# Graph kernel on one core: one-hots of the grouping stage laid out chunk by chunk, ranks summed over 25 matmuls, group places in hundreds

**Trace summary.** The page is one execution under the profiler, slowest core; times in us unless marked ns, Lnnn a source line. Parts: engine busy times, 40 slices in busy tenths (PEclk is TensorE's granted clock), DMA queues, the critical chain, the costliest instruction groups (busy, mean ns, idle before and its releaser), DMA issues.

```text
span 14141.4 us, 239248 instructions
## 1 busy us (share of the span) xinstructions
PE 6081.8 (43%) x74518; PEld 4739.1 (34%) x74519; DVE 9349.9 (66%) x10636; ACT 2416.0 (17%) x6205; POOL 5998.1 (42%) x6123
## 2 busy tenths in 40 slices
PE   0555555552015655555555656567622222222222
PEld 0333333331004455445544544453222222222221
DVE  4888888888019888988998998897333333333333
ACT  0000000000006611661265126511100000000000
POOL 6000000000767700770176027500377777777776
PEclk9655555555555599559855985697555555555555
DMA  3111111100017787778777877786311011101101
GB/s 110 59 36 36 36 36 36 36 24 13 4 35 258 262 289 244 264 256 304 247 263 263 301 244 262 268 301 222 134 7 7 7 7 7 7 7 7 7 7 8
DMA packets 624438, 1740.66 MB, mean 123 GB/s; under 512 B 189896, under 2 KB 308642, under 8 KB 624130
## 3 DMA queue, kind: packets, MB, share of 16 engines
q1 hardware_dynamic: 344112, 1242.46, 26.9%
q0 software_dynamic: 266464, 496.67, 11.5%
q10 hardware_dynamic: 13810, 0.91, 0.1%
HBM read 1089.71 MB, written 649.56 MB: 123 GB/s over the span
## 4 chain that ended last, share of the span: by engine, by line
DVE 28%; POOL 20%; PE 17%; issue 15%; DMA 14%; DVEq 3%; ACT 2%; SPq 0%; ACTq 0%; POOLq 0%
POOL arena L759 15%; DVE arena L1149 7%; DMA edge_feature_rows<-arena,staged_to 7%; PE ps L1517 5%; DVE arena L965 4%; POOL group_records L723 3%; DMA arena<-group_source_rows 3%; PE ps L1420 3%; DMA arena<-node_relation_table,arena 3%; DVE arena L964 2%; PE ps L1429 2%; DVEq L1161 2%; DVE arena L1138 2%; ACT arena L1324 2%; PE ps L1412 2%
## 5 line engine op out<-in xcount | busy, mean ns | idle before, releaser
L759 POOL DMA_INDIRECT arena<-node_relation_table,arena x3180 | 3015.3, 948 | 1964.2 <-issue 1964.2
L1138 DVE TENSOR_SCALAR arena<-arena,pcol 128x3968 bf16<-128x3968 uint8 x572 | 2485.1, 4345 | 277.9 <-DMA arena<-group_source_rows 138.9
L747 POOL DMA_INDIRECT edge_feature_rows<-arena,staged_to x2288 | 2207.0, 965 | 816.7 <-issue 499.5
L1570 PE MATMUL ps<-arena 128*128 128x32 bf16 x19080 | 927.9, 194 | 3070.8 <-issue 2484.4
L1502 PE MATMUL ps<-arena 128*128 x18304 | 1698.4, 273 | 1212.2 <-ACT arena L1324 821.5
L1149 DVE TENSOR_TENSOR arena<-iota_h,block_dst 128x4096 bf16<-128x4096 bf16 x888 | 2031.7, 2288 | 131.3 <-issue 98.6
L1570 PEld LDWEIGHTS ps<-arena 128*128 128x128 bf16 x19080 | 838.5, 108 | 3160.9 <-issue 3158.0
L1502 PEld LDWEIGHTS ps<-arena 128*128 128x128 bf16 x18304 | 1371.7, 134 | 1539.3 <-issue 1533.5
L1517 PE MATMUL ps<-arena 128*128 128x98 bf16 x28416 | 1443.8, 208 | 1019.5 <-DVE arena L1149 933.0
L1324 ACT CAST arena<-ps 128x784 bf16<-128x784 f32 x2288 | 1843.0, 817 | 0.3
L1243 DVE COPY arena<-arena 128x15 int32 x212 | 39.6, 187 | 2684.9 <-DMA arena<-node_relation_table,arena 2684.9
(11 more groups left out here) (269 smaller groups left out, 6685.4 us busy)
## 6 DMA issues: line engine op xcount, KB each, us to landing
arena<-edge_feature_rows SPq DMA_DIRECT2D x888, 784.0 KB, 4.6
arena<-group_source_rows SPq DMA_DIRECT2D x572, 512.0 KB
edge_feature_rows<-zero_row SPq DMA_DIRECT2D x25, 3920.0 KB, 13.5
node_relation_table<-arena SPq DMA_DIRECT2D x98, 765.0 KB, 3.5
arena<-node_relation_table,arena POOLq DMA_INDIRECT x3180, 2.4
edge_feature_rows<-arena,staged_to POOLq DMA_INDIRECT x2288
arena<-in_edge_attr SPq DMA_DIRECT2D x25, 1000.0 KB, 6.4
group_records<-arena POOLq DMA_INDIRECT x500, 2.1
```

The costliest lines, as they stand in the source:

```text
L747: pool.indirect_dma_start(edge_rows, bass.IndirectOffsetOnAxis(ap=staged_to[:, par, j:j + 1], axis=0), got[:, par, j, :], None).then_inc(s ...
L759: pool.indirect_dma_start(rows2[:, h, u, :], None, tab2, bass.IndirectOffsetOnAxis(ap=staged[:, h, u:u + 1], axis=0)).then_inc(s_rows[h], 16)
L1138: v.tensor_scalar(oh_src[:, par, 0:most, 0:P], rows[:, 0:most, :], pcol1[:, 0:1], None, ALU.is_equal)
L1570: last = pe.matmul(ps_flat[:, bass.ds(spans[k] * (S * H) + w * H, H)], hot, parts[:, h, part, u + k, :], start=False, stop=False, skip_gro ...
```

**Starting point.**

- time, median of 2 runs: 14139.15 us (14136.74 to 14141.55)
- the profiled execution: its time / span: 14143.23 / 14141.4 us
- VectorE busy: 9349.9 us (66%)
- TensorE matmul / weight load: 6081.8 (43%) / 4739.1 us (34%)
- GpSimd busy: 5998.1 us (42%)
- ScalarE busy: 2416.0 us (17%)

**Task.**

```python
def _gcn_layer(nodes, senders, receivers, update_fn):
    n = update_fn(nodes)
    sender_deg = segment_sum(ones, senders); receiver_deg = segment_sum(ones, receivers)
    n = n * rsqrt(maximum(sender_deg, 1.0))[:, None]
    n = segment_sum(n[senders], receivers)
    return n * rsqrt(maximum(receiver_deg, 1.0))[:, None]
...
x = _layernorm(x + _L0_gnn_ref(x, src, dst, ...))      # four _gcn_layer in a row
    e = concatenate([z_src, z_e, z_dst], axis=1) @ Wa.T
    msg = einsum('ei,eio->eo', h_src, W_rel[rel_type]) * e
    h_out = segment_sum(msg, dst)
x = _layernorm(x + _L1_gnn_ref(x, edge_attr_16, ..., src, dst, edge_type_90))
```

**Change tried.** One-hots are laid out with the chunk outside and the number inside, so a chunk's operand of TensorE is contiguous; each key is stored twice in a row, so that pairs of elements are compared. The ranks are summed by 25 matmuls of 98 columns into a bank, in place of five of 490 and a reduction over five by VectorE, and ScalarE copies them out. The slot values are made by three products instead of one. The group places are worked out a hundred at a time (GP), and GpSimd waits for each hundred. Some semaphores are merged. The buffers of span blocks are six (BUFS) in both.

```diff
-        oh_w = carve(BSUP * WINDOWS * SUP, BF16).rearrange("p (s w k) -> p s w k", s=BSUP, k=SUP)
-        oh_lo = carve(2 * P * SUP, BF16).rearrange("p (a n k) -> p a n k", a=2, k=SUP)
+        oh_w = carve(BSUP * WINDOWS * SUP, BF16).rearrange("p (s k w) -> p s k w", s=BSUP, k=SUP)
+        oh_lo = carve(2 * P * SUP, BF16).rearrange("p (a k n) -> p a k n", a=2, k=SUP)
...
+            def mark_each(dest, values):
+                n = dest.shape[2]
+                return v.tensor_tensor(
+                    paired(dest), iota_h[:, 0:n].rearrange("p (n t) -> p n t", t=2)[:, None, :, :].to_broadcast(
+                        (P, SUP, n // 2, 2)),
+                    values[:, :, None, :].to_broadcast((P, SUP, n // 2, 2)), ALU.is_equal)
...
-                v.tensor_copy(lo_b[:, 0:PIECE], sd_lo[:, 0, :])
+                v.tensor_copy(lo_d, wide(sd_lo[:, 0, :, None], 2))
+                v.tensor_copy(hi_d, wide(sd_hi[:, 0, :, None], 2))
...
-                def read_ranks(j):
-                    m = 5 * h + j
-                    v.wait_ge(s_rb, i * TB + (m + 1))
-                    last = v.tensor_reduce(ranks[:, j, :, :],
-                                           ps[:, 2 * (m % 2):2 * (m % 2) + 2, 0:5 * WINDOWS].rearrange("p a (w k) -> p a w k", k=5),
-                                           AX_X, ALU.add)
-                    last.then_inc(s_rb_free, 1)
...
-                    v.tensor_tensor(oh_w[:, j, :, :], iota_b[:, 0:WINDOWS, :],
-                                    hi_b[:, None, cols].to_broadcast((P, WINDOWS, SUP)), ALU.is_equal).then_inc(s_ohw, 1)
+                    mark_each(oh_w[:, j, :, :], hi_d[:, cols, :]).then_inc(s_ohw, 1)
                     v.wait_ge(s_hd, i * TB + (m + 4))
-                    v.tensor_tensor(oh_lo[:, m % 2, :, :], iota_b,
-                                    lo_b[:, None, cols].to_broadcast((P, P, SUP)), ALU.is_equal).then_inc(s_ohlo, 1)
-                    if j:
-                        read_ranks(j - 1)
+                    mark_each(oh_lo[:, m % 2, :, :], lo_d[:, cols, :]).then_inc(s_ohlo, 1)
...
-                    link(v.tensor_tensor(looked, oh_w[:, j, :, :], wide(e_base[:, j, :, None], SUP), ALU.mult))
-                    link(v.tensor_reduce(pos[:, j * SUP:(j + 1) * SUP], looked.rearrange("p w k -> p k w"), AX_X, ALU.add))
+                    link(v.tensor_tensor(looked, oh_w[:, j, :, :],
+                                         e_base[:, j, None, :].to_broadcast((P, SUP, WINDOWS)), ALU.mult))
+                    link(v.tensor_reduce(pos[:, j * SUP:(j + 1) * SUP], looked, AX_X, ALU.add))
...
-                    v.tensor_tensor(oh_v[:, m % 2, :, :, :],
-                                    oh_s[:, m % 2, None, :, :].to_broadcast((P, 3, SLOTS, SUP)),
-                                    vals[:, :, None, cols].to_broadcast((P, 3, SLOTS, SUP)), ALU.mult).then_inc(s_ohv, 1)
+                    for a in range(3):
+                        last = v.tensor_tensor(paired(oh_v[:, m % 2, :, a, :]), paired(oh_s[:, m % 2, :, :]),
+                                               vals[:, a, cols, None, :].to_broadcast((P, SUP, SLOTS // 2, 2)), ALU.mult)
+                    last.then_inc(s_ohv, 1)
...
-            link(v.tensor_tensor(place, place, grp_r, ALU.add))
...
-            v.sem_inc(s_place, 1)
+            for k in range(NSUP * SETS // GP):
+                cols = slice(k * GP, (k + 1) * GP)
+                link(v.tensor_tensor(lookup, wide(grp_w[:, cols, None], WINDOWS),
+                                     iota[:, None, 0:WINDOWS].to_broadcast((P, GP, WINDOWS)), ALU.is_gt))
+                link(v.tensor_tensor(lookup, lookup, set_step[:, None, :].to_broadcast((P, GP, WINDOWS)), ALU.mult))
+                link(v.tensor_reduce(place[:, cols], lookup, AX_X, ALU.add))
...
+                v.tensor_copy(place_i[:, cols], place[:, cols]).then_inc(s_place, 1)
...
-            pool.wait_ge(s_place, 1)
             for s in range(NSUP):
+                if s * SETS % GP == 0:
+                    pool.wait_ge(s_place, s * SETS // GP + 1)
...
+                for j in range(BSUP):
+                    m = 5 * h + j
+                    act.wait_ge(s_rb, i * (2 * BSUP) + (m + 1))
+                    act.copy(ranks[:, j, :, :], ps[:, 2 * (m % 2):2 * (m % 2) + 2, 0:WINDOWS]).then_inc(s_rb_free, 1)
...
-                    for q in range(5):
-                        pe.matmul(ps[:, r, 0:5 * WINDOWS], before_b[:, :], oh_w[:, j, :, 5 * q:5 * q + 5],
-                                  start=q == 0, stop=q == 4)
-                    for q in range(5):
-                        last = pe.matmul(ps[:, r + 1, 0:5 * WINDOWS], ones_b[:, :], oh_w[:, j, :, 5 * q:5 * q + 5],
-                                         start=q == 0, stop=q == 4)
+                    for q in range(SUP):
+                        pe.matmul(ps[:, r, 0:WINDOWS], before_b[:, :], oh_w[:, j, q, :], start=q == 0, stop=q == SUP - 1)
+                    for q in range(SUP):
+                        last = pe.matmul(ps[:, r + 1, 0:WINDOWS], ones_b[:, :], oh_w[:, j, q, :],
+                                         start=q == 0, stop=q == SUP - 1)
                     last.then_inc(s_rb, 1)
                     pe.wait_ge(s_ohlo, c + 1)
                     for k in range(SUP):
-                        last = pe.matmul(tally, oh_lo[:, m % 2, :, k], oh_w[:, j, :, k], start=False, stop=False,
+                        last = pe.matmul(tally, oh_lo[:, m % 2, k, :], oh_w[:, j, k, :], start=False, stop=False,
                                          skip_group_check=True)
```

More of the change, by code:

```diff
@@ L31 @@
 BIG = 8388608.0
+GP = 100
 WSHIFT = 65536.0
@@ L197, in build @@
         area(0, AT_C)
-        iota_b = carve(P * BATCH, BF16).rearrange("p (n k) -> p n k", k=BATCH)
         recb = carve(2 * PIECE * 4).rearrange("p (a s f) -> p a s f", a=2, s=BSUP)
@@ L203, in build @@
         hi_b = carve(PIECE + 1, BF16)
[L204 to L207, removed]
+        hi_d, lo_d, phi_d, sk_d = (carve(2 * PIECE, BF16).rearrange("p (k t) -> p k t", t=2) for _ in range(4))
+        vals = carve(3 * 2 * PIECE, BF16).rearrange("p (a k t) -> p a k t", a=3, t=2)
         tri = carve(SUP * SUP + 1, BF16)[:, 0:SUP * SUP].rearrange("p (a b) -> p a b", a=SUP)
@@ L213, in build @@
         sk_i = carve(PIECE, I32)
-        oh_w = carve(BSUP * WINDOWS * SUP, BF16).rearrange("p (s w k) -> p s w k", s=BSUP, k=SUP)
-        oh_lo = carve(2 * P * SUP, BF16).rearrange("p (a n k) -> p a n k", a=2, k=SUP)
-        oh_p = carve(2 * P * SUP, BF16).rearrange("p (a n k) -> p a n k", a=2, k=SUP)
-        oh_s = carve(2 * SLOTS * SUP, BF16).rearrange("p (a n k) -> p a n k", a=2, k=SUP)
-        oh_v = carve(2 * 3 * SLOTS * SUP, BF16).rearrange("p (a v n k) -> p a v n k", a=2, v=3, k=SUP)
+        oh_w = carve(BSUP * WINDOWS * SUP, BF16).rearrange("p (s k w) -> p s k w", s=BSUP, k=SUP)
+        oh_lo = carve(2 * P * SUP, BF16).rearrange("p (a k n) -> p a k n", a=2, k=SUP)
+        oh_p = carve(2 * P * SUP, BF16).rearrange("p (a k n) -> p a k n", a=2, k=SUP)
+        oh_s = carve(2 * SLOTS * SUP, BF16).rearrange("p (a k n) -> p a k n", a=2, k=SUP)
+        oh_v = carve(2 * 3 * SLOTS * SUP, BF16).rearrange("p (a k v n) -> p a k v n", a=2, v=3, k=SUP)
         looked_flat = carve(WINDOWS * SUP)
-        looked = looked_flat.rearrange("p (w k) -> p w k", k=SUP)
+        looked = looked_flat.rearrange("p (k w) -> p k w", k=SUP)
         same = looked_flat[:, 0:ceil_div(BSUP * SUP * SUP, 2)].bitcast(BF16)[:, 0:BSUP * SUP * SUP].rearrange(
@@ L246, in build @@
         area(0, AT_DST)
-        lookup = carve(100 * WINDOWS).rearrange("p (g w) -> p g w", w=WINDOWS)
+        lookup = carve(GP * WINDOWS).rearrange("p (g w) -> p g w", w=WINDOWS)
         grp_i = carve(NSUP * SETS, I32)
@@ L345, in build @@
         s_bd_zero = sem("blockdiag_zeroed")
-        s_bd = sem("blockdiag_loaded")
+        s_bd = sem("blockdiag_and_x_loaded")
         s_dst = sem("dst_loaded")
-        s_x = sem("x_loaded")
         s_x0 = sem("x_zeroed")
@@ L377, in build @@
         s_srt_cp = sem("sorted_records_copied")
-        s_first = sem("first_dst_loaded")
-        s_key_st = sem("first_dst_stored")
+        s_key_st = sem("first_dst_loaded_then_stored")
         s_key_ld = sem("first_dst_spread")
@@ L436, in build @@
         s_place = sem("group_places_ready")
+        s_dst_lo = sem("slot_dst_begun")
         s_raw = sem("groups_placed")
@@ L575, in _ @@
             sp.dma_start(first[0:CP, :], rec.rearrange("(p q r) f -> p q r f", q=CQ, r=P)[:, :, 0, 1]
-                         ).then_inc(s_first, 16)
-            sp.wait_ge(s_first, 16)
+                         ).then_inc(s_key_st, 16)
+            sp.wait_ge(s_key_st, 16)
             sp.dma_start(first_dram.rearrange("(p q) -> p q", q=CQ), first[0:CP, :]).then_inc(s_key_st, 16)
@@ L581, in _ @@
             sp.dma_start(fill_rows, turned_raw).then_inc(s_prefill, 16)
-            sp.wait_ge(s_place, 1)
-            sp.wait_ge(s_key_st, 16)
```

(65 more changed lines are left out.)

**Predicted.** TensorE was taken to decide the grouping passes' gain, with VectorE's full bound as the other case. 230 + 290 + 124 - 28 = 616 us gained, so 13,525 us, 8 in 10 between 13,370 and 13,730.

**Outcome.** The kernel now needs 5.3% less time.

The kernel takes 13384.3 us (13374.52 to 13394.08, 2 runs) against 14139.15 us: the ratio is 0.9466, with a 95% interval of 0.9425 to 0.9507. It is faster by 5.3%.

A forecast was written before the change was run, and what follows sets the result against it.

The forecast's parts named there:

- the step on the group places: Places and scatter of the groups: a hundred scatters hide one block's 31 us, so four blocks, 124 us, leave the path.
- the lookup's reduction: Position lookup in the grouping passes: contiguous reading cuts 4.51 us to about 2.65 us, 125 times, 230 us gained.
- TensorE's time for a superchunk: Rank and tally matmuls in grouping: 5 to 5.5 us against 8.2, so about 290 of 447 us come back.
- its other bound: Grouping passes: if VectorE bounds fully, 430 us come back in place of 290.
- The slot values and the doubled keys: Grouping: three products for one cost 38 us, doubled keys about 30, scatter's 40 us of waits vanish; net 28 lost.
- The waits for the scatter matmuls: Slot phases of grouping: the scatter's 40 us of waits vanish.
- The rival on the slower side: Grouping: contiguous 98-column matmuls still cost 183 ns, superchunk 13.7 us, kernel about 14,490 us; slower was given 0.03.

**Why the prediction held, and where its terms were off.**

The forecast was 13,525 us, as 616 us gained. The measured gain is 755 us: 13384.3 us lies within the range of 13,370 to 13,730, 14 us from its fast end. The direction was right, and so was the reason given for most of the gain; how much of VectorE's time TensorE would give back was sized too low, and the step on the group places failed. The misses went in opposite directions and partly cancelled, which is luck: 174 us more from the passes' rank section (16 of them from faster one-hots, which no term held) and 41 from the slots and keys, 68 less from the places.

**Main cause.** The window one-hots, which stream through TensorE in the rank and tally matmuls, lay 25 elements apart and now lie side by side. Before, a tally matmul of 98 columns took 183 ns and a superchunk (25 chunks) about 8 us of TensorE, while VectorE had 3.4 us of one-hots for it and stood waiting 180 us at the rank read and 120 us at the low one-hots. Both waits are gone (0.2 us are left). The section of a pass from the first one-hot to the first step on the ranks fell from 984 to 520 us over the 25 passes, 464 us: 301 of waits, 147 of VectorE's own rank read, 16 of one-hots that are made a little faster. That the layout did it, and not the shorter way of the ranks, is shown: with the ranks summed in five matmuls and read by VectorE as before, but on contiguous one-hots, the kernel took 13527.96 us, 144 us more than the changed kernel, about the read's own 146.5 us, and the waits stayed away. The same layout took the lookup's reduction from 4513 to 2706 ns, 226 us. Waits and reduction are 526 of the 755 us. The grouping passes, 709 us shorter, are accounted for with 464 us of that section, 228 of the lookup and 48 of the slot phases, less 35 of the doubled keys.

**The term that failed most: TensorE's time for a superchunk.** The prediction priced the new rank and tally matmuls at 5 to 5.5 us a superchunk, on the ground that the lower clock would hold for much of it, and so let only 290 of 447 us (the rank read and the two waits) come back. Measured are 3.38 us from the second superchunk of a pass on, and all 447 came back. Only the first 50 of the 375 rank and tally matmuls of a pass ran below the full granted clock (2.22 us for 25, at 0.50, which is 1.2 GHz), after slot matmuls at 0.50 and 5.7 us in which TensorE had idled; from then on the clock was 1.00 (2.4 GHz) and 25 took 1.29 us. The prediction leaned on the row PEclk of the page before. That row and the two that go with it, whole, with their forty digits each (the rows printed above hold three more, in the stretch of the passes):

```profile
PE   0555555552015655555555656567622222222222
...
DVE  4888888888019888988998998897333333333333
...
PEclk9655555555555599559855985697555555555555
```

Such a digit is a mean over three passes. In a pass of the old kernel the clock was 0.50 in the slot matmuls and 0.79 on average in the rank and tally matmuls behind them, at 1.00 for part of that time. In the changed kernel that average is 0.89, and the low clock falls mostly in the slot matmuls, where it decides nothing: 25 of them take 2.18 us while VectorE needs 3.80 us for their operands. VectorE sets the pace now, and the prediction had this as its other bound, 430 us.

**Which operand.** The prediction took the rate of 51 ns from a later stage in which both operands are contiguous and didn't say which one mattered. With the tally's weights alone strided the changed kernel lost 34 us (73 ns a matmul, and 32 us of waits of VectorE came back); with the weights alone made contiguous in the old kernel it stayed at 14139.96 us (179 ns a matmul). The stride of the streamed operand is nearly the whole cost, and it hardly hangs on the clock: 25 matmuls of the strided tally took 4.57 us at a granted clock of 0.91 to 1.00, and the slot matmuls of the same stride, at 0.50, took 174 ns each. The Trainium skill, "SBUF — State Buffer", section "Door 1: The DMA port swizzle (why `[64,N]` ≈ `[32,N]`)", says that SBUF is read in lines of 16 bytes and that each step to a new line costs; a stride of 25 bf16 elements, 50 bytes, opens a new line each time. The streamed operand agrees (179 to 183 against 51 ns), the weights at the same stride pay much less (73 against 51).

**The lookup's reduction** was priced from a long contiguous reduction at 1.057 ns an element, 2.65 us a piece (2450 elements at that rate are 2.59) and 230 us in all; it took 2.71 us and gave 226.

**The slot values and the doubled keys.** Three products in place of one were put at 38 us lost; they cost 10.6 us of busy time (193.2 for 182.6), since products that follow each other overlap: three in a row took 1.54 us against 1.46, and not three times the 0.59 us of one. The doubled keys cost about 35 us (1.4 us a pass), where 30 were forecast. The waits for the scatter matmuls, about 40 us, vanished as forecast. With them and the cheaper products each slot phase went from 20.9 to 19.0 us, 48 us in all, so that this group, put at 28 us lost, comes out about 13 us ahead.

**The group places.** The step that failed: a hundred scatters would hide VectorE's 31 us of work on the next hundred places, so that four such blocks, 124 us, would leave the path. VectorE's work was hidden, but it slowed what hid it: eight instructions with two SBUF tensors as inputs, 10.4 us each, held one of GpSimd's scatters each for nearly their whole length, and the 500 scatters took 720 us where they had taken 645. The stage became 56 us shorter. With all places put back ahead of the scatters the kernel took 13429.32 us, 45 us more, and its last scatter started 55 us later, so the hundreds are worth 45 to 55 us. With each of these instructions cut into ten short ones it took 13338.86 us, 45 us less than the changed kernel: the hold is that of single instructions. It takes two inputs and not only length: beside a reduction of 10.4 us and an instruction of 4.3 us, both with one input, the scatters kept to about 1 us.

**The rival on the slower side**, 183 ns for each new matmul, needed a cause other than the stride of the streamed operand; none showed: the new rank matmuls had 57 to 59 ns of busy time each.

What isn't settled: the streamed one-hots' layout was never changed by itself in the old kernel, so the share of the waits that is its own comes from the three runs on the rank sum and on the tally's weights together. Nor does any run show why the weights pay so much less for the same stride.

**What to carry to other kernels.**

Lay out an operand that TensorE streams so that its columns are adjacent, before thinking of the number of matmuls: 50 short rank matmuls a superchunk on contiguous one-hots took TensorE 362 us in all, ten long ones on strided one-hots 514 us, and ten long ones on contiguous one-hots 349 us. VectorE's waits at the rank read and at the low one-hots went with that stride. Read the granted clock in the stretch that bounds, not as a stage's mean. And before work of VectorE is moved under GpSimd's indirect DMAs, look for long instructions with two SBUF inputs and cut them up: ten short ones for each long one gave about 45 us here.

**What the runs showed of the hardware.**

- A matmul of 98 bf16 columns with the streamed operand 50 bytes apart took 179 to 183 ns; with only its weights so, 73 ns at the full granted clock; with both contiguous, 51 ns at it.
- At a granted clock of 1.00 and at 0.50 alike the strided matmuls took about the same, 183 ns (98 columns) and 174 ns (96 columns).
- A VectorE reduction of 2450 fp32 values from SBUF took 4513 ns with a step of 25 values and 2706 ns side by side; from PSUM, 980 values took 1178 ns side by side and 1172 ns with a step of 98.
- A GpSimd indirect DMA took 0.96 us alone or beside a VectorE reduction, 10.0 to 10.4 us beside an instruction of 10.4 us with two SBUF tensors as inputs, 4.5 to 5.0 us beside such a one of 4.3 us, and 1.87 us beside such ones of 1.1 us. Beside an instruction of 4.3 us with one SBUF input it took 0.95 to 1.1 us.
